# Fused patch embedding, attention and quantised feed-forward: cross-partition maxima on TensorE, and a last stage with half of its tiles in f32

## The diff under test

The three sums or maxima over partitions no longer run on GpSimd: TensorE turns the column of partial results into a row, VectorE reduces the row and spreads the result along a row, and TensorE turns that back into a column in PSUM. The split of the QKV weights goes to ScalarE (high part, with the scale folded in) and VectorE (low part). In the last stage VectorE clips `XNT` in place against bounds in units of `xn`; an even tile is multiplied in f32 straight from there by the ternary weight in f32 (`wf_sb`), six matmuls; an odd one is split by ScalarE (high) and VectorE (low) and takes twelve f16 matmuls. The products of one tile lie side by side in two PSUM banks, four such sets, and one VectorE operation of 768 columns adds them to `H`. GpSimd takes no part in that stage. The copy of the turned probabilities (`PT`) leaves out the 16 unused columns of each 64. TensorE's wait for the output weights moves to their first use, and the load of the QKV weights is issued earlier.

```diff
-        PT = [sb(f"PT{i}", [P, 4, P]) for i in range(2)]
+        PT = [sb(f"PT{i}", [P, 4, 2 * S]) for i in range(2)]
...
+        SUMS = {"weights": (11, 3), "mean": (0, 1), "gamma": (5, 1)}
+        ORDER = list(SUMS)
+        turned = psC[:, 0:P]
+        whole = psC[:, P:2 * P]
+        def pe_rows(pe, which):
+            at, n = SUMS[which]
+            if k := ORDER.index(which):
+                pe.wait_ge(row_all, k)
+            nc.tensor.transpose(turned[0:n, :], small[:, at:at + n], ident[:]).then_inc(row_mm, 1)
+        def pe_columns(pe, which):
+            n = SUMS[which][1]
+            pe.wait_ge(row_all, ORDER.index(which) + 1)
+            nc.tensor.transpose(whole[:, 0:n], spread[0:n, :], ident[0:n, 0:n]).then_inc(col_mm, 1)
+        def dve_across(dve, which, op):
+            n = SUMS[which][1]
+            k = ORDER.index(which)
+            dve.wait_ge(row_mm, k + 1)
+            nc.vector.tensor_reduce(small[0:n, 20:21], turned[0:n, :], AX.X, op).then_inc(row_red, 1)
+            dve.wait_ge(row_red, k + 1)
+            if k > 0:
+                dve.wait_ge(col_mm, k)
+            if op == ALU.max:
+                a = nc.vector.tensor_scalar(spread[0:n, :], turned[0:n, :], small[0:n, 20:21], None, ALU.max)
+            else:
+                a = nc.vector.tensor_scalar(spread[0:n, :], turned[0:n, :], 0.0, small[0:n, 20:21], ALU.mult, ALU.add)
+            a.then_inc(row_all, 1)
...
+                if (s, t) == (-1, 1):
+                    pe.wait_ge(wq_max, 2)
+                    pe_rows(pe, "weights")
+                    pe_columns(pe, "weights")
+                if (s, t) == (0, 4):
+                    pe.wait_ge(s_abs, 1)
+                    pe_rows(pe, "mean")
+                if (s, t) == (0, 6):
+                    pe_columns(pe, "mean")
...
-                    nc.scalar.activation(PT[un % 2][:], psP[:], ACT.Copy).then_inc(p_ev, 1)
+                    nc.scalar.activation(PT[un % 2][:].rearrange("p k (v s) -> p k v s", v=2),
+                                         psP.rearrange("p k (v s) -> p k v s", v=2)[:, :, :, 0:S], ACT.Copy).then_inc(p_ev, 1)
...
+                if (s, t) == (0, 4):
+                    dve_across(dve, "mean", ALU.add)
+                if (s, t) == (0, 7):
+                    dve.wait_ge(col_mm, 2)
+                    nc.vector.tensor_scalar(small[:, 2:3], whole[:, 0:1], 1.0 / (E * E), None, ALU.mult).then_inc(s_prep, 1)
...
+        ysets = [p[:].rearrange("p a b -> p (a b)")[:, 0:R * E] for p in pairs]
...
-                iterations(pool, pool_iteration, mean)
-                pool.wait_ge(g_max, 1)
-                nc.gpsimd.partition_all_reduce(small[:, 6:7], small[:, 5:6], P, bass.bass_isa.ReduceOp.max).then_inc(g_all, 1)
-                pool.wait_ge(g_all, 1)
-                def pool_low2(s, b):
-                    pool.wait_ge(x_hi, s + 1)
-                    nc.gpsimd.tensor_tensor(xhl[b][:, 1, :], xq[b], xhl[b][:, 0, :], ALU.subtract).then_inc(x_lo, 1)
-                quantised(pool, pool_low2)
...
-                act.wait_ge(wq_sc, 7)
-                nc.scalar.activation(wq16[:].rearrange("p w k n -> p w (k n)")[:, 0, :], wq_in, ACT.Copy).then_inc(wq_hi, 1)
+                act.wait_ge(wq_sc, 3)
+                for g in range(3):
+                    nc.scalar.activation(wq16_parts[:, 0, :, g, :], wq_parts[:, :, g, :], ACT.Identity, bias=small[:, 9:10],
+                                         scale=wq_scale[:, g:g + 1]).then_inc(wq_hi, 1)
...
+                    if split(s):
+                        n = splits(s)
+                        act.wait_ge(x_cl, s + 1)
+                        if n > 2:
+                            act.wait_ge(y_mm, s - 3)
+                        nc.scalar.activation(xhl[n % 2][:, 0, :].unsqueeze(1), XNT[:, s:s + 1, :], ACT.Identity,
+                                             bias=small[:, 9:10], scale=small[:, 10:11]).then_inc(x_hi, 1)
...
+                dve_across(dve, "weights", ALU.max)
+                dve.wait_ge(col_mm, 1)
+                nc.vector.scalar_tensor_tensor(bound, whole[:, 0:3], BOUND, small[:, 14:17], ALU.mult,
                                                ALU.add).then_inc(wq_sc, 1)
...
+                    dve.wait_ge(wq_hi, g + 1)
+                    nc.vector.scalar_tensor_tensor(wq16_parts[:, 1, :, g, :], wq_parts[:, :, g, :], scale[:, g:g + 1],
+                                                   wq16_parts[:, 0, :, g, :], ALU.mult, ALU.subtract).then_inc(wq_lo, 1)
...
-                step(nc.vector.scalar_tensor_tensor(wt.rearrange("p k n -> p (k n)"), flat, small[:, 3:4], below, ALU.is_gt,
-                                                    ALU.subtract))
+                step(nc.vector.scalar_tensor_tensor(flat, flat, small[:, 3:4], below, ALU.is_gt, ALU.subtract))
+                step(nc.vector.tensor_copy(wt.rearrange("p k n -> p (k n)"), flat))
...
-                dve.wait_ge(g_all, 1)
-                nc.vector.reciprocal(small[:, 7:8], small[:, 6:7]).then_inc(g_sc, 1)
...
+                nc.vector.tensor_scalar(small[:, 6:7], whole[:, 0:1], CLIP / QB, None, ALU.mult).then_inc(g_sc, 1)
+                nc.vector.tensor_scalar(small[:, 43:44], whole[:, 0:1], -CLIP / QB, None, ALU.mult).then_inc(g_sc, 1)
...
+                def dve_clip(s):
+                    x = XNT[:, s:s + 1, :]
+                    nc.vector.tensor_scalar(x, x, small[:, 6:7], small[:, 43:44], ALU.min, ALU.max).then_inc(x_cl, 1)
+                def dve_low2(s):
+                    n = splits(s)
+                    dve.wait_ge(x_hi, n)
+                    low = xhl[n % 2]
+                    nc.vector.scalar_tensor_tensor(low[:, 1, :].unsqueeze(1), XNT[:, s:s + 1, :], small[:, 10:11],
+                                                   low[:, 0, :].unsqueeze(1), ALU.mult, ALU.subtract).then_inc(x_lo, 1)
+                def dve_add(s):
+                    dve.wait_ge(y_mm, s + 1)
                     h = H[:, s:s + 1, :]
-                    for r in range(R):
-                        dve.wait_ge(y_mm, s * 3 + r + 1)
-                        nc.vector.scalar_tensor_tensor(h[:, :, r * E:(r + 1) * E], ybank[3 * b + r][:, 0:E].unsqueeze(1),
-                                                       small[:, 8:9], h[:, :, r * E:(r + 1) * E],
-                                                       ALU.mult, ALU.add).then_inc(y_ev, 1)
-                def dve_one(s, b):
-                    if not (s == ST - 1):
-                        dve_clip(s + 1, 1 - b)
-                    if not first(s, 1):
-                        dve_add(s - 1, 1 - b)
-                dve_clip(0, 0)
-                quantised(dve, dve_one)
-                dve_add(ST - 1, 1)
+                    factor = small[:, 8:9] if split(s) else small[:, 2:3]
+                    nc.vector.scalar_tensor_tensor(h, ysets[s % 4].unsqueeze(1), factor, h,
+                                                   ALU.mult, ALU.add).then_inc(y_ev, 1)
+                dve_clip(0)
+                dve_clip(1)
+                for s in range(ST):
+                    if s + 2 < ST:
+                        dve_clip(s + 2)
+                    if s + 1 < ST and split(s + 1):
+                        dve_low2(s + 1)
+                    dve_add(s)
...
+                pe.wait_ge(o_ev, 2 * ST)
+                for s in range(ST):
+                    if s >= 4:
+                        pe.wait_ge(y_ev, s - 3)
+                    if split(s):
+                        pe.wait_ge(x_lo, splits(s))
+                        x = xhl[splits(s) % 2]
+                        parts, weights = [x[:, 0, :], x[:, 1, :]], wt
+                    else:
+                        pe.wait_ge(x_cl, s + 1)
+                        parts, weights = [XNT[:, s, :]], wf_sb
                     for r in range(R):
-                        if not first(s, 2):
-                            pe.wait_ge(y_ev, s * 3 - 5 + r)
-                        for w in range(2):
+                        for w, part in enumerate(parts):
                             for k in range(KT):
-                                mm = nc.tensor.matmul(ybank[3 * b + r][:, 0:E],
-                                                      xhl[b][:, w, (k * R + r) * P:(k * R + r + 1) * P], wt[:, k, :],
-                                                      start=(w == 0 and k == 0), stop=(w == 1 and k == KT - 1))
-                        mm.then_inc(y_mm, 1)
-                quantised(pe, pe_one)
+                                mm = nc.tensor.matmul(ysets[s % 4][:, r * E:(r + 1) * E],
+                                                      part[:, (k * R + r) * P:(k * R + r + 1) * P], weights[:, k, :],
+                                                      start=(w == 0 and k == 0), stop=(w == len(parts) - 1 and k == KT - 1))
+                    mm.then_inc(y_mm, 1)
```

More of the change, by code:

```diff
@@ L80, in build @@
         pmax = sb("pmax", [P, ST])
+        spread = sb("spread", [P, P])
         small = sb("small", [P, 48])
```

(116 more changed lines are left out.)

3 lines of the change are left out of this document (removed).

## The program it belongs to

```python
h = concat([patches(x) @ W.T + b + pos_emb, txt], axis=1)          # 128 x 48 x 256
h = h + attn(layernorm(h), W_qkv, b_qkv, W_out, b_out)             # 16 slices of the rows, causal, softmax
xn = layernorm(h, eps=0.001) * ln_gamma + ln_beta
beta = mean(abs(weight))
w_q = clip(round(weight / (beta + 1e-5)), -1, 1)
gamma = max(abs(xn))                                               # over everything
xq = clip(xn * 128 / gamma, -128 + 1e-5, 128 - 1e-5)
h = h + (xq @ w_q) * (gamma * beta / 128)
```

## Baseline

| | before |
|---|---|
| median of 3 runs | 709.69 us (707.75 to 712.31) |
| the profiled execution's own time | 704.63 us |
| its span in the profile | 702.8 us |
| TensorE busy | 575.6 us (82%) |
| VectorE busy | 535.9 us (76%) |
| ScalarE busy | 348.9 us (50%) |
| GpSimd busy | 307.6 us (44%) |
| mean granted TensorE clock | 0.919 of full speed |

### One profiled run, no edit

How to read it: one execution, slowest core, us unless ns; L and a number is a source line. 1 busy time by engine, 2 the same in 40 slices (tenths; PEclk the granted TensorE clock), 3 DMA queues, 4 the chain that set the end, 5 groups by cost and what they waited for, 6 DMA issues and landing times.

```text
span 702.8 us, 23927 instructions
## 1 busy us (share of the span) xinstructions
PE 575.6 (82%) x10400; PEld 424.6 (60%) x10400; DVE 535.9 (76%) x999; ACT 348.9 (50%) x675; POOL 307.6 (44%) x333
## 2 busy tenths in 40 slices
PE   4374989998989898989898989898999899853554
PEld 3242666676767676767676767676776667642333
DVE  4563678788888888888888888888878877534697
ACT  0131645455555555555555555556564736332562
POOL 0332535354535353636363636363636353200554
PEclk9576999999999999999999999999999896765699
DMA  7101010101010101010101010100000000000133
GB/s 231 55 29 46 2 49 3 47 2 48 3 48 2 48 3 48 2 48 2 49 3 47 3 47 3 47 2 25 3 10 2 3 3 3 2 1 0 78 126 157
DMA packets 11848, 23.29 MB, mean 33 GB/s; under 512 B 2144, under 2 KB 5856, under 8 KB 11744
## 3 DMA queue, kind: packets, MB, share of 16 engines
q1 hardware_dynamic: 11744, 21.77, 9.2%
HBM read 13.37 MB, written 6.29 MB: 28 GB/s over the span
## 4 chain that ended last, share of the span: by engine, by line
DVE 37%; PE 35%; issue 13%; POOL 8%; ACT 4%; DMA 1%; SPq 1%; POOLq 0%; DVEq 0%; ACTq 0%
PE psA L329 6%; PE psO L264 6%; PE psA L304 6%; DVE Sm L537 5%; PE psS L235 5%; DVE qT L649 4%; PE psP L248 4%; DVE z L602 4%; DVE O L560 4%; DVE qkv L639 3%; DVE kT L649 3%; POOL kp L510 3%; DVE mx L541 3%; DVE st L654 2%; PE psC L365 2%
## 5 line engine op out<-in xcount | busy, mean ns | idle before, releaser
L485 POOL TENSOR_TENSOR Pr<-Sm,mx 128x384 f32<-128x384 f32 x128 | 109.7, 858 | 256.9 <-DVE mx L541 249.1
L401 ACT ACTIVATE PT<-psP 128x512 f32<-128x512 f32 x128 | 78.0, 609 | 179.4 <-PE psP L248 179.0
L537 DVE SCALAR_TENSOR_TENSOR Sm<-psS,small,mask 128x384 f32<-128x384 f32 x128 | 76.3, 596 | 80.9 <-PE psS L235 80.9
L329 PE MATMUL psA<-wq,hT 128*128 128x384 f16 x576 | 113.6, 337 | 17.9 <-DVE qkv L639 15.6
L264 PE MATMUL psO<-PT,vT 48*17 48x48 f32 x4096 | 115.9, 209 | 1.9 <-ACT PT L401 1.8
L264 PEld LDWEIGHTS psO<-PT,vT 48*17 48x17 f32 x4096 | 96.4, 97 | 33.0 <-issue 27.1
L248 PE MATMUL psP<-ident,Pr 128*128 128x128 f32 x512 | 87.5, 296 | 8.2 <-ACT Pr L406 8.2
L235 PEld LDWEIGHTS psS<-kT,qT 32*48 32x48 f16 x4096 | 65.8, 98 | 42.0 <-issue 39.6
L235 PE MATMUL psS<-kT,qT 32*48 32x48 f16 x4096 | 82.4, 182 | 1.4 <-DVE kT L649 1.4
L329 PEld LDWEIGHTS psA<-wq,hT 128*128 128x128 f16 x576 | 50.2, 100 | 53.7 <-DVE qkv L639 17.7
L406 ACT ACTIVATE Pr<-Pr 128x384 f32<-128x384 f32 x128 | 66.8, 522 | 15.8 <-POOL Pr L485 15.8
(11 more groups left out here) (97 smaller groups left out, 803.8 us busy)
## 6 DMA issues: line engine op xcount, KB each, us to landing
xp<-x_patches SPq DMA_DIRECT2D x16, 384.0 KB, 3.5
out<-H SPq DMA_DIRECT2D x16, 384.0 KB, 2.3
H<-txt_whole SPq DMA_DIRECT2D x16, 240.0 KB
H<-emb SPq DMA_DIRECT2D x32, 40.0 KB
tw_sb<-tok_w SPq DMA_DIRECT2D x1, 768.0 KB, 5.1
O<-w_qkv SPq DMA_DIRECT2D x1, 768.0 KB, 6.2
H<-emb SPq DMA_DIRECT2D x16, 48.0 KB
bq_sb<-b_qkv SPq DMA_DIRECT2D x1, 384.0 KB, 7.2
```

Of the source, the lines that this page charges most:

```text
L329: mm = nc.tensor.matmul(A_bank(par, 3 + 2 * r + ch)[:, 0:384], hT16[:, hw, k, r * P:(r + 1) * P], wq16[:, ww, k, ch * 384:(ch + 1) * 384], ...
L401: nc.scalar.activation(PT[un % 2][:], psP[:], ACT.Copy).then_inc(p_ev, 1)
L485: nc.gpsimd.tensor_tensor(Pr[t % 2][:, :, 0:S], Sm[t % 2][:], mx[t % 2][:].unsqueeze(2).to_broadcast([P, SLOTS, S]), ALU.subtract).then_in ...
L537: nc.vector.scalar_tensor_tensor(Sm[t % 2][:], psS[t % 2][:, :, 0:S], unscale, mask[:].unsqueeze(1).to_broadcast([P, SLOTS, S]), ALU.mult, ...
```

## On the chip

The edit saved 4.4% of the run time.

| | before | after |
|---|---|---|
| median | 709.0 us | 678.08 us (676.74 to 681.56, 4 runs) |
| the profiled execution's own time | 704.63 us | 681.56 us |
| its span | 702.8 us | 679.7 us |
| PE, DVE, ACT, POOL busy, us | 575.6, 535.9, 348.9, 307.6 | 585.8, 526.4, 318.0, 276.9 |
| mean granted TensorE clock | 0.919 | 0.930 |

The ratio is 0.9564 (95% interval 0.9515 to 0.9614), 30.9 us less. The two profiled executions differ by 23.1 us only: that of before was shorter than its timed runs, that of after is the longest of its four. The difference of the two traces is therefore read stage by stage, and sizes of effects are taken from medians.

A forecast was written before the change was run, and what follows sets the result against it. GpSimd's cross-partition maxima were taken to bound the opening, VectorE the last stage, TensorE mostly busy between. Gains of 4 and 5 us (opening), 13 and 4 less 2 (last stage) and 2 (copy) made 26: 684 us, between 673 and 696.

The forecast's parts named there:

- The last stage: the step that failed: Last stage: 2.2 us per tile instead of 3.01, 13 us gained over 16 tiles.
- GpSimd's late start and late last signal: Last stage: GpSimd starting late and signalling last on the chain; their removal was to give 4 us more.
- a first tile at the low clock: Last stage: the first f32 tile at a low TensorE clock was to return 2 of 4 us.
- "level": Last stage: per pair of tiles, VectorE needs 4.2 us and TensorE 4.1 us, so neither clearly sets the pace.
- a clip is short without GpSimd: Last stage: a clip that ran without GpSimd took 0.55 us; two clips per pair were counted at 1.2 us.
- The opening: Start of the kernel: GpSimd's cross-partition work goes, gaining 4 us before tile 0 and 5 us at the mean.
- The term at the mean: Opening: the mean of the weights cost 6.26 us on GpSimd; 5 us was to be gained there.
- while GpSimd forms the weight maximum: Opening: the chain was said to stand still for 6.83 us during GpSimd's forming of this maximum.
- The prediction's way to a slower kernel: Last stage at TensorE's lower clock: a pair over 6 us, opening's gains lost in load waits, 713 us; slower: 0.02.
- The narrow copy: Between opening and last stage: the narrowed ScalarE copy gives perhaps 2 us, since TensorE rarely waits for it.

## Afterwards

### Why the prediction held, and which step of it failed

The forecast was 684 us, between 673 and 696, and the kernel takes 678.08 us against 709.0. The main cause of the gain of 30.9 us is that no reduction across partitions runs on GpSimd any more. With the two reductions of the opening put back the kernel took 693.67 us, 15.6 more. With the old last stage put back it took 682.19 us, 4.1 more, and with the last reduction on GpSimd ahead of that old stage 692.98 us, another 10.8. The three parts make 30.5 us; in this order 26.4 of them are the reductions and 4.1 the new form of the last stage; 4.1 us is less than the runs with the old stage differ among themselves (680.13 to 688.17 us). The last reduction ahead of the new stage, in which GpSimd takes no part, was not run: so it is not shown whether the new form alone would have earned the 10.8 us too.

**The last stage: the step that failed.** The prediction took the 3.01 us per tile of the old stage as the price of its form, and set against it 2.2 us for half of the tiles in f32, fewer additions and no GpSimd: 13 us. It gave 4 us more for GpSimd's late start and late last signal, less 2 for a first tile at the low clock: 15 us in all. The stage, from its first work on tile 0 to the end, did shorten by 14.9 us, from 55.6 to 40.7, and a tile does take 2.1 us. But the old form, run behind a maximum from TensorE, takes 2.17 us per tile as well, and 43.2 us in all. The 3.01 us were a rhythm. GpSimd came late to its first subtraction, and from the seventh tile on each clip of VectorE began 0.14 us behind a subtraction of 1.64 us and lasted 1.91 us instead of 0.56, the high part waited for the clip, and the next subtraction for the high part. An ordinary GpSimd instruction of 2.75 us ahead of the loop brought the same rhythm and 55.2 us (one of the four runs of that kernel took 683.27 us, where the others took about 692, and has no trace). So the late start, a part of the 4 us, was the dear term: it costs 12 us in the old form. That the sum for the stage came out is luck in so far as the old form was not what made it slow. Why the first tiles lead into one rhythm or the other is not shown. What the prediction lacked was the question why a loop of these operations stood in that order and whether it had another. The Trainium skill, "SBUF — State Buffer", section "Who interferes with whom", says that "Issue order, not op shape, decides who blocks" where VectorE and GpSimd contend for their shared port; the two traces agree, with 1.91 us for a clip that starts behind a subtraction and 0.56 us for the same clip ahead of one, which then takes 1.78 us instead of 1.64.

**The f32 tiles.** They are right for the new form: with no tile in f32 VectorE sets 2.44 us per tile (683.07 us), with all of them TensorE sets 2.59 (686.13 us), and half and half 2.1. The prediction's "level" at 4.1 and 4.2 us for a pair was near the 4.19 measured, in part by luck: its 0.40 us for an f32 multiplication is the length of one instruction, and the trace shows two for each multiplication, which overlap (12 in 2.59 us for the six of a tile); the odd tile took 1.47 us instead of 1.7. The new form with every tile split is no better than the old one in its quick rhythm (stages of 44.9 and 43.2 us): against that rhythm, to leave GpSimd idle gains nothing by itself.

**GpSimd beside VectorE.** That a clip is short without GpSimd was right: 0.67 us, and 1.27 us when idle work of GpSimd is added beside the stage, which then costs 8.4 us.

**The opening.** The prediction counted 9 us, 4 before tile 0 and 5 at the mean. Tile 0 is normalised 4.45 us earlier, the first subtraction of the attention begins 11.25 us earlier, and by the first transposition of attention outputs it is 13.7 us, of which the two reductions, put back, take 11.4. The term at the mean was too small. The words "while GpSimd forms the weight maximum" were wrong too: VectorE used that maximum at 18.56 us, and the 6.83 us on the chain were GpSimd coming back to its next ordinary instruction. Such a gap of 6.8 to 7.7 us follows each of the three reductions, and the mean and the last maximum had one of 5.8 us ahead of them as well.

**The clock.** The prediction's way to a slower kernel, TensorE at its lower clock through the last stage, did not come about: the granted clock was 0.50 of full speed, the lower of its two levels, for the first f32 tile, which took 5.46 us instead of 2.59, and 1.00 from 646.9 us on. So 2.9 us were returned where 2 had been counted. **The narrow copy** of the turned probabilities was counted at 2 us; with the wide copy of 512 columns back the kernel took 679.16 us, which the spread does not separate from none.

What stays open: the traces of the two kernels alone differ by less than the medians, since their iterations, from first to last transposition of outputs, took 527.6 us before and 533.3 after, and no run shows why. Single runs of before range from 699 to 712 us, and the longer ones show a lower mean granted clock (0.929 at a span of 698.0 us, 0.918 at 705.2). Which part of that range comes from the rhythm of the last stage and which from the clock wasn't tried.

### What to carry to other kernels

A GpSimd reduction across partitions is cheap by its row (0.4 us) and dear by its neighbours: look at when GpSimd's next instruction starts, and who waits for it. Where VectorE and GpSimd work in one loop, compare an operation's length in different places of the trace before taking the period as the price of the work; a loop can hold a poor order that one late start gave it, and moving that start may be worth more than rewriting the loop.

### What was not expected of the hardware

One ordinary instruction of 2.75 us ahead of a 16-tile loop lengthened it by 12.0 us, because the loop kept to its end the order that it had reached by the sixth tile: 3.01 us per tile instead of 2.17. And the way back from a reduction on GpSimd to ordinary instructions took 6.8 to 7.7 us in before, while the maximum ahead of the last stage, by two turns on TensorE and two operations of VectorE, took 1.46 us in after (636.88 to 638.34).
